# Two inverse roots in one GpSimd instruction, the negated rows of y moved to ScalarE, and new instruction orders on every engine

### What is the reference?

```python
# layer 0
h = relu(layernorm(x))
A = tanh((h @ h.T / (|h| |h|.T)) * b / 8) * 8
A = exp(A) * adj
x = x + (A / rowsum(A)) @ h @ W.T + bias
# layer 1
h = relu(layernorm(x))
P = softmax(l2norm(h) @ l2norm(y).T + (1 - adj) * -1e10)
x = x + 0.5 * (P @ y) + 0.5 * h
```

### What does the change do?

Three things. For the centred groups 1 to 4 one `pow` over both rows of `moments` gives 1/std and 1/length, where there were two instructions; it waits for both inputs, and readers of 1/std in these groups wait for it. The eight negations of y's high half go from VectorE to ScalarE, each with its own semaphore. All five tables of order are new. On ScalarE `split_y(0)` and `square_y(0)` now stand ahead of `copy_q0(1)`, on which the first scores wait; the copies `split_y(5..7)` stand among the weights of layer 1, and so do five of the negations.

```diff
 SCALAR_AT = dict(
-    weights=[10, 13, 14, 17, 19, 23, 24, 27, 35, 36, 42, 43, 45, 48, 49, 52, 68, 69, 70, 72, 73, 74, 75, 77, 78,
-        79, 80, 81, 82, 83, 84, 85],
+    weights=[12, 14, 17, 18, 20, 21, 27, 28, 34, 35, 40, 42, 45, 48, 49, 52, 68, 69, 70, 71, 75, 76, 78, 82, 83,
+        84, 85, 86, 87, 90, 91, 93],
...
-    copy_keys=[2, 8, 11, 15, 16, 34, 38, 41],
+    copy_keys=[4, 8, 10, 15, 22, 33, 39, 41],
     square_own=[0, None],
     make_q0=[1, None],
-    copy_q0=[3, 5],
-    split_q0=[4, 6],
+    copy_q0=[3, 7],
+    split_q0=[2, 9],
...
-    split_y=[28, 29, 31, 55, 59, 61, 62, 66],
-    square_y=[7, 9, 32, 57, 58, 60, 67, 76],
+    split_y=[5, 30, 57, 61, 66, 79, 80, 81],
+    negate_y=[23, 55, 59, 72, 73, 88, 89, 92],
+    square_y=[6, 11, 29, 58, 60, 62, 67, 77],
...
 VECTOR_AT = dict(
-    mask=[27, 40, 41, 42, 47, 52, 55, 63, 68, 74, 75, 78, 80, 82, 83, 86, 116, 119, 122, ...
+    mask=[25, 34, 43, 45, 52, 53, 59, 64, 69, 70, 74, 75, 76, 81, 82, 84, 108, 110, 113, ...
...
-    negate_y=[69, 71, 72, 98, 99, 102, 104, 114],
+    negate_y=[None, None, None, None, None, None, None, None],
...
 POOL_AT = dict(
-    rstd_x=[4, 5, 6, 7, 12, 13, 14, 15],
+    rstd_x=[6, None, None, None, None, 13, 14, 15],
     inv_own=[0, 1],
-    inv_x=[None, 3, 8, 10, 16, 21, 23, 24],
-    cast_yT=[2, 9, 11, 17, 18, 19, 20, 22],
+    inv_x=[None, 3, 10, 11, 12, 19, 20, 23],
+    cast_yT=[2, 4, 5, 7, 8, 9, 17, 18],
...
 DMA_AT = dict(
-    load_x=[None, 0, 1, 4, 5, 7, 8, 10],
-    load_adj=[6, 12, 13, 15, 16, 17, 19, 20],
-    load_w=[9],
-    load_y=[2, 3, 11, 14, 18, 21, 22, 23],
+    load_x=[None, 0, 2, 3, 4, 7, 8, 13],
+    load_adj=[6, 9, 15, 16, 17, 18, 19, 20],
+    load_w=[12],
+    load_y=[1, 5, 10, 11, 14, 21, 22, 23],
...
+        both = lambda g: g > 0 and centred(g)
+        rstd_done = lambda g: (x_inv, g) if both(g) else (x_rstd, count(lambda k: not both(k), g))
...
+            def negate_y(g):
+                act.wait_ge(y_hi, g + 1)
+                nc.scalar.activation(vals[1][:, 1, group(g), 0:D], vals[1][:, 0, group(g), 0:D], ACT.Copy,
+                                     scale=-1.0).then_inc(y_negated[g], 1)
...
             def inv_x(g):
-                pool.wait_ge(x_ss[g], 1)
-                inverse_root(roots[:, g, 1, :], moments[:, g, 1, :], x_inv)
+                if both(g):
+                    pool.wait_ge(x_var, g + 1)
+                    pool.wait_ge(x_ss[g], 1)
+                    inverse_root(roots[:, g, :, :], moments[:, g, :, :], x_inv)
+                else:
+                    pool.wait_ge(x_ss[g], 1)
+                    inverse_root(roots[:, g, 1, :], moments[:, g, 1, :], x_inv)
...
             def add_y(g):
-                pool.wait_ge(y_negated, count(rows_by_dma, g))
+                pool.wait_ge(y_negated[g], 1)
```

More of the change, by code:

```diff
@@ L43 @@
 TENSOR_AT = dict(
[L44 to L48, removed]
+    scores=[6, 7, 9, 11, 13, 14, 16, 17, 20, 21, 26, 29, 31, 32, 34, 36, 48, 49, 50, 51, 53, 56, 57, 59, 61, 63,
+        64, 67, 68, 70, 71, 74],
+    turn_keys=[2, 3, 5, 8, 10, 22, 25, 28],
+    spread_rows=[0],
+    turn_q0=[1, 4],
     turn_att=[40, 46],
@@ L51 @@
     turn_q1=[45, 52],
-    products=[13, 16, 17, 20, 22, 24, 27, 30, 32, 35, 37, 38, 39, 42, 43, 44, 53, 56, 59, 61, 64, 65, 68, 69,
-        71, 74, 75, 76, 77, 78, 79, 80],
+    products=[12, 15, 18, 19, 23, 24, 27, 30, 33, 35, 37, 38, 39, 42, 43, 44, 54, 55, 58, 60, 62, 65, 66, 69,
+        72, 73, 75, 76, 77, 78, 79, 80],
     keep_warm=[None, None, None, None],
@@ L57 @@
 SCALAR_AT = dict(
-    weights=[10, 13, 14, 17, 19, 23, 24, 27, 35, 36, 42, 43, 45, 48, 49, 52, 68, 69, 70, 72, 73, 74, 75, 77, 78,
-        79, 80, 81, 82, 83, 84, 85],
-    exps=[12, 18, 20, 21, 22, 25, 26, 37, 39, 40, 44, 46, 47, 50, 51, 53, None, None, None, None, None, None,
+    weights=[12, 14, 17, 18, 20, 21, 27, 28, 34, 35, 40, 42, 45, 48, 49, 52, 68, 69, 70, 71, 75, 76, 78, 82, 83,
+        84, 85, 86, 87, 90, 91, 93],
+    exps=[13, 16, 19, 24, 25, 26, 31, 37, 38, 43, 44, 46, 47, 50, 51, 53, None, None, None, None, None, None,
@@ L61 @@
         None, None, None, None, None, None, None, None, None, None],
     rectify_x=[None, None, None, None, None, None, None, None],
-    split_x=[None, None, None, None, None, None, 30, 33],
+    split_x=[None, None, None, None, None, None, 32, 36],
     square_x=[None, None, None, None, None, None, None, None],
-    copy_keys=[2, 8, 11, 15, 16, 34, 38, 41],
+    copy_keys=[4, 8, 10, 15, 22, 33, 39, 41],
     square_own=[0, None],
     make_q0=[1, None],
-    copy_q0=[3, 5],
-    split_q0=[4, 6],
+    copy_q0=[3, 7],
@@ L70 @@
+    split_q0=[2, 9],
     split_yT=[None, None, None, None, None, None, None, None],
     negate_yT=[None, None, None, None, None, None, None, None],
-    split_y=[28, 29, 31, 55, 59, 61, 62, 66],
-    square_y=[7, 9, 32, 57, 58, 60, 67, 76],
+    split_y=[5, 30, 57, 61, 66, 79, 80, 81],
+    negate_y=[23, 55, 59, 72, 73, 88, 89, 92],
+    square_y=[6, 11, 29, 58, 60, 62, 67, 77],
     copy_att=[54, 63],
     copy_att_T=[56, 65],
-    split_q1=[64, 71],
-    store=[None, 86],
+    split_q1=[64, 74],
@@ L78 @@
+    store=[None, 94],
 )
 VECTOR_AT = dict(
[L81 to L84, removed]
+    mask=[25, 34, 43, 45, 52, 53, 59, 64, 69, 70, 74, 75, 76, 81, 82, 84, 108, 110, 113, 115, 118, 119, 123,
+        125, 126, 127, 130, 131, 135, 136, 137, 141],
@@ L85 @@
+    low=[None, None, None, None, None, None, None, None, None, None, None, 79, 80, None, 83, 86, 111, 112, 116,
+        117, 120, 121, 124, 128, 129, 132, 133, 134, 138, 139, 140, 142],
     stats_own=[0, 2],
-    stats_x=[None, 5, 10, 15, 21, 32, 33, 38],
-    var_x=[12, 13, 19, 20, 34, 36, 37, 44],
+    stats_x=[None, 4, 9, 15, 18, 32, 42, 44],
+    var_x=[8, 14, 20, 21, 37, 40, 46, 47],
     shift_x=[None, None, None, None, None, None, None, None],
     centre_own=[1, 3],
-    centre_x=[None, 6, 14, 23, 24, None, None, None],
@@ L91 @@
[L91 to L100, removed]
+    centre_x=[None, 7, 11, 17, 22, None, None, None],
+    norm_x=[None, None, None, None, None, 48, 51, 54],
@@ L101 @@
+    square_own=[None, 6],
+    square_x=[None, 13, 28, 30, 36, 57, 60, 67],
+    ones_x=[26, 27, 38, 39, 56, None, None, None],
+    low_keys=[None, 16, 23, 29, 49, 58, None, None],
+    low_x=[None, None, None, None, None, None, 55, 63],
+    scale_x=[12, 24, 31, 35, 50, 62, 65, 68],
+    take_rows=[5],
+    make_q0=[None, 10],
+    low_q0=[19],
     square_y=[None, None, None, None, None, None, None, None],
-    max_y=[46, 66, 85, 97, 103, 105, 111, 136],
+    max_y=[41, 77, 78, 88, 97, 102, 103, 122],
@@ L103 @@
     low_yT=[None, None, None, None, None, None, None, None],
-    negate_yT=[58, 59, 70, 76, 77, 95, 96, 101],
+    negate_yT=[33, 61, 66, 71, 72, 73, 94, 98],
     low_y=[None, None, None, None, None, None, None, None],
-    negate_y=[69, 71, 72, 98, 99, 102, 104, 114],
[L107 to L116, removed]
@@ L117 @@
-    base_1=[153, 154],
-    finish=[155, 156],
+    negate_y=[None, None, None, None, None, None, None, None],
+    sum_1=[85, 96],
+    residual=[87, 100],
+    stats_1=[89, 101],
+    var_1=[91, 105],
+    centre_1=[90, 104],
+    square_1=[92, 106],
+    max_1=[93, 107],
+    make_q1=[95, 109],
+    low_q1=[99, 114],
+    half_1=[143, 144],
+    base_1=[145, 146],
+    finish=[147, 148],
 )
 POOL_AT = dict(
-    rstd_x=[4, 5, 6, 7, 12, 13, 14, 15],
+    rstd_x=[6, None, None, None, None, 13, 14, 15],
@@ L123 @@
     inv_own=[0, 1],
-    inv_x=[None, 3, 8, 10, 16, 21, 23, 24],
-    cast_yT=[2, 9, 11, 17, 18, 19, 20, 22],
-    add_yT=[25, 26, 31, 34, 35, 42, 46, 52],
-    add_y=[27, 28, 29, 37, 44, 45, 48, 49],
-    inv_y=[30, 32, 33, 38, 39, 47, 50, 51],
+    inv_x=[None, 3, 10, 11, 12, 19, 20, 23],
+    cast_yT=[2, 4, 5, 7, 8, 9, 17, 18],
+    add_yT=[21, 22, 24, 25, 26, 28, 37, 40],
+    add_y=[27, 33, 38, 39, 42, 45, 46, 47],
+    inv_y=[16, 29, 30, 31, 34, 41, 43, 44],
     low=[None, None, None, None, None, None, None, None, None, None, None, None, None, None, None, None, None,
@@ L130 @@
         None, None, None, None, None, None, None, None, None, None, None, None, None, None, None],
-    len_1=[36, 40],
-    rstd_1=[41, 43],
+    len_1=[32, 36],
+    rstd_1=[35, 48],
 )
 DMA_AT = dict(
-    load_x=[None, 0, 1, 4, 5, 7, 8, 10],
-    load_adj=[6, 12, 13, 15, 16, 17, 19, 20],
-    load_w=[9],
-    load_y=[2, 3, 11, 14, 18, 21, 22, 23],
+    load_x=[None, 0, 2, 3, 4, 7, 8, 13],
+    load_adj=[6, 9, 15, 16, 17, 18, 19, 20],
+    load_w=[12],
+    load_y=[1, 5, 10, 11, 14, 21, 22, 23],
@@ L256, in two_layers @@
         shift_col = sb("shift_col", [P, 1], F32)
-        neg_half = sb("neg_half", [P, 2 * GT], F32)
+        neg_half = sb("neg_half", [P, 2, GT], F32)
         ident = sb("ident", [P, P], F32)
@@ L268, in two_layers @@
         yT_added, yT_negated = by_group("yT_added", by_dma), by_group("yT_negated", by_dma)
-        y_added = by_group("y_added", rows_by_dma)
```

(18 more changed lines are left out.)

### Where does the old version spend its time?

The page is one execution under the profiler, slowest core; times in us unless marked ns, Lnnn a source line. Parts: engine busy times, 40 slices in busy tenths (PEclk is TensorE's granted clock), DMA queues, the critical chain, the costliest instruction groups (busy, mean ns, idle before and its releaser), DMA issues.

```text
span 117.6 us, 3222 instructions; the slowest of 8 cores (116.9 to 117.6 us)
## 1 busy us (share of the span) xinstructions
PE 102.9 (87%) x1018; PEld 85.1 (72%) x1018; DVE 103.0 (88%) x271; ACT 86.2 (73%) x212; POOL 58.1 (49%) x67
## 2 busy tenths in 40 slices
PE   0085999999999799999977978999999999999970
PEld 0054355849597699999977956899997958779970
DVE  0459999999799989879999868999999899999952
ACT  1544999999979999999999988969696544444000
POOL 5072684892191079999019492999980050000000
PEclk9999999999999999999999999999999999999998
DMA  3599999999999999999930774058995023000002
GB/s 56 97 249 309 289 241 264 248 284 204 331 346 342 235 305 293 257 223 143 113 42 0 109 89 30 0 45 56 79 66 36 3 6 45 0 0 6 0 0 89
DMA packets 13540, 16.26 MB, mean 138 GB/s; under 512 B 4947, under 2 KB 11476, under 8 KB 12500
## 3 DMA queue, kind: packets, MB, share of 16 engines
q1 hardware_dynamic: 6704, 12.78, 37.8%
q0 software_dynamic: 6528, 3.15, 28.4%
q10 hardware_dynamic: 292, 0.13, 0.4%
HBM read 18.94 MB, written 0.26 MB: 163 GB/s over the span
## 4 chain that ended last, share of the span: by engine, by line
PE 58%; DMA 14%; SPq 10%; issue 5%; DVE 5%; ACT 5%; DVEq 0%; ACTq 0%
DMA adj<-adjT 14%; PE O L494 9%; PE S L466 8%; PE O L499 8%; PE S L467 8%; PE S L468 8%; PE O L503 8%; PE O L501 8%; SPq L335 4%; SPq L341 2%; SPq L338 2%; DVE rows L739 2%; SPq L347 1%; PE T L425 1%; ACT wts L626 1%
## 5 line engine op out<-in xcount | busy, mean ns | idle before, releaser
L626 ACT ACTIVATE wts<-S,key_scale 128x256 f32<-128x256 f32 (+1 forms) x96 | 44.9, 569 | 12.4 <-PE S L468 7.7
L1059 POOL TENSOR_TENSOR roots<-moments,neg_half 128x4 f32<-128x4 f32 (+1 forms) x17 | 18.2, 1081 | 20.9 <-DVE squares_x L768 13.5
L867 DVE TENSOR_TENSOR wts<-adj,wts 128x1024 f32<-128x1024 f32 x22 | 26.5, 1221 | 2.3 <-ACT wts L633 1.4
L466 PE MATMUL S<-q_T,keys 128*128 128x256 f16 (+1 forms) x92 | 28.0, 305 | 0.5 <-ACT wts L626 0.5
L468 PE MATMUL S<-q_T,keys 128*128 128x256 f16 (+1 forms) x92 | 28.0, 305 | 0.0
L467 PE MATMUL S<-q_T,keys 128*128 128x256 f16 (+1 forms) x92 | 28.0, 305 | 0.0
L503 PE MATMUL O<-vals,wts_lo 128*128 128x129 f16 x160 | 27.9, 219 | 0.0
L499 PE MATMUL O<-vals,wts 128*128 128x129 f16 x160 | 27.9, 221 | 0.0
L501 PE MATMUL O<-vals,wts 128*128 128x128 f16 x160 | 27.8, 218 | 0.0
L1059 POOL TENSOR_TENSOR key_scale<-y_ss,neg_half 128x4 f32<-128x4 f32 x8 | 19.8, 2656 | 11.7 <-DVE y_ss L823 11.7
L873 DVE TENSOR_TENSOR wts_lo<-wts 128x1024 f16<-128x1024 f32 x20 | 23.9, 1220 | 0.3
(11 more groups left out here) (91 smaller groups left out, 131.3 us busy)
## 6 DMA issues: line engine op xcount, KB each, us to landing
adj<-adjT SPq DMA_DIRECT2D x8, 1024.0 KB, 16.4
y_rows<-y_keys SPq DMA_DIRECT2D x8, 256.0 KB, 9.1
keys<-yT POOLq DMA_DIRECT2D x16, 128.0 KB, 9.0
rows<-x_keys SPq DMA_DIRECT2D x7, 256.0 KB, 7.5
vals<-y_keys POOLq DMA_DIRECT2D x8, 128.0 KB, 8.5
out<-x_res SPq DMA_DIRECT2D x1, 192.0 KB, 2.0
x_res<-x_own SPq DMA_DIRECT2D x1, 128.0 KB, 3.6
x_res<-x_own SPq DMA_DIRECT2D x1, 64.0 KB, 2.1
```

The lines of the kernel that those rows point to most:

```text
L466: nc.tensor.matmul(o, k[:, 0, :], q[:, 0, :], start=True, stop=False)
L626: last = nc.scalar.activation(e[:, c], S[i % 2][:, c], ACT.Exp if layer else ACT.Tanh, scale=key_scale[layer][:, t0 + j:t0 + j + 1])
L867: nc.vector.tensor_tensor(tiles(wts[i % SLOTS]), a, tiles(e), ALU.mult).then_inc(wts_ready, 1)
L1059: nc.gpsimd.tensor_tensor(out_, in_, neg_half[:, 0:in_.shape[1]], ALU.pow).then_inc(ready, 1)
```

### How fast was the old version?

| | us |
|---|---|
| median of 3 runs | 118.08 (117.82 to 118.34) |
| the profiled execution: time | 119.16 |
| the profiled execution: span of the slowest core | 117.6 (all cores 116.9 to 117.6) |
| busy: TensorE, VectorE, ScalarE, GpSimd | 102.9, 103.0, 86.2, 58.1 |
| ScalarE busy in 0 to 15, 30 to 45, 45 to 60 us | 7.49, 14.34, 14.79 of 15 each |
| TensorE busy in 60 to 75, 90 to 105 us | 12.40, 15.00 of 15 each |
| ScalarE busy in 90 to 105 us | 7.88 of 15 |
| GpSimd: 17 inverse roots of x and of the own rows | 18.2, 1.08 each |
| DMA from GpSimd that adds y to its negative, issue to landing | 8.5 (median), 4.5 to 10.2 |

### What happened to the run time?

The kernel now needs 1.5% more time.

The changed kernel takes 119.93 us (median of 4 runs, 119.65 to 120.09) where the kernel before took 118.21 (117.82 to 118.40): ratio 1.0147, 95% interval 1.0112 to 1.0183. It is slower by 1.7 us.

What follows compares the result with a forecast made beforehand. Layer 0 was taken as bound by ScalarE and layer 1 by TensorE. The time before, plus a later start, less a gain mostly between the layers, gave 118.1 + 1.2 - 0.8 = 118.5 us, range 116.8 to 120.3.

Steps and rivals of the forecast that it cites:

- the likeliest case: Whole kernel: slower than before, chance 0.43, with the time put at 118.5 us.
- the gain of 0.8 us: Mostly between the layers: joined roots on GpSimd and negations taken off VectorE together save 0.8 us.
- the late start: Start of layer 0: y's copy and four squarings ahead of q's second copy delay tanh by about 1.2 us net.
- What bounds the kernel: Whole kernel: ScalarE's start, its layer 0 work, the passage between layers and TensorE's layer 1 add up to the time.
- the hand-over: Between ScalarE's layer 0 and TensorE's layer 1: a term of the time, where most of the 0.8 us gain was expected.
- Nothing charged for layer 1: Layer 1: three copies and five negations, some 5 us more on ScalarE, fit its rest and cost nothing.
- The way to the faster side: From 60 to 75 us: new orders close TensorE's 2.6 us idle, early y work absorbs the start; 116.6 us, faster 0.34.

### Why the prediction held in its sum and missed in its steps

The forecast was 118.5 us, 0.4 above the time before, in a range of 116.8 to 120.3, with slower the likeliest outcome. Measured were 119.93, 1.7 us slower. The direction and the range held; the likeliest case was a quarter of the loss. That the range held owes something to luck: the gain of 0.8 us was not there, less of the late start came through than was charged, one cost was not seen and another was put at nothing.

The main cause of the loss is the new orders of all engines, in layer 0 and in layer 1. On the slowest core the changed kernel ends layer 0's first half at 61.29 us and takes 53.68 more to its last matmul; the kernel with the old orders, roots joined and one wait moved, has 60.30 and 52.87 on its slowest: 1.0 us is lost in layer 0 and 0.8 in layer 1. Restoring the way to the first tanh and loading x of group 7 ahead of `adj` of group 1, with nothing else undone, took the ratio from 1.0147 to 1.0078. The rest, 0.8%, was not taken apart by a run. The traces show some of it: from the end of layer 0's first half to the last matmul the changed kernel takes 53.18 us on six cores and 53.6 to 53.7 on two, the kernel before 52.89 on all. In the old orders the joined roots cost 0.24% (0.08 to 0.40). Neither they nor the negations were undone within the new orders, so what each costs there is not shown.

- **What bounds the kernel.** It was said that the end is ScalarE's start, plus its layer 0, plus the hand-over, plus TensorE's layer 1. The later terms held: in the kernel before every core took 10.53 us for the hand-over and 52.89 from the end of layer 0's first half to the last matmul. The first two don't simply add. In the kernel before tanh began at 13.53 us on one core and at 15.29 on another, and their layer 0 ended its first half at 60.55 and 60.75: ScalarE's layer 0 took 45.2 to 46.9 us with its waits, and a later start met fewer of them. In the changed kernel it took 44.5 to 44.7 on the three cores that began last. With the early load in place it took 44.55 us on five cores, wherever tanh began between 16.1 and 16.7 us; there the rule holds.
- **The late start, +1.2 us.** The scores began late as forecast, at 12.54 us (median of the cores) for 11.25 in the kernel before and 10.80 in the old orders with the joined roots. Less came through than was charged: tanh began at 14.97, for 14.66 and 13.96, and layer 0's first half ended at 60.84, for 60.59 and 60.12, the late load included. The mechanism was wrong too. Blamed were y's copy and squares ahead of the copy of q on ScalarE; in the trace ScalarE had done with them and stood 0.77 us for q. What came late stood earlier in two other lists: VectorE squared the own rows only after a wait for x of group 1 and the sum with the bias (at 8.14 us, median of the cores, and at 6.54 in the kernel before), and TensorE turned two groups of keys ahead of the first scores. Undoing only TensorE's part and one place on VectorE left tanh at 15.3; undoing all of it, and nothing else, the kernel took 119.97 us.
- **The late load.** It was not in the prediction at all. The table of transfers was in the diff: x of group 7 had moved from right behind W to behind `adj` of group 1 and two more loads of y. Five cores waited 1.2 to 1.8 us for it, those that had started early. With the whole start restored all eight waited, 0.9 to 2.3 us, and with the load moved too none did.
- **The joined roots and lighter VectorE, -0.8 us.** This is the term that failed most: no row shows a gain. The join was priced as four instructions of 1.1 us saved; a joined root takes 1.65 us against 2.2 for two, and GpSimd has 1% of the chain that ended last. VectorE was to wait 0.7 us for roots; in the changed kernel it waits 1.8 us for them on every core (two waits, 0.5 of it for a joined root) and 0.7 for the root of layer 1's queries, where it waited 0.2. What the join costs is an input more to wait for: alone in the old order it made the kernel 3.06% slower, by one wait of 2.04 us and, on three cores, 3.4 us at half the granted clock behind it, and moving one instruction took 2.8 of that away. From layer 0's end to the first weights of layer 1, where the gain was expected, the changed kernel takes 10.53 us, as the kernel before.
- **Nothing charged for layer 1.** Charged was zero, for 3 us of rest in one stretch and 7 in the next. Measured were 0.3 us on every core and 0.4 to 0.5 more on two. The 0.3 is a stop of TensorE at about 76 us, where its new list has scores in place of products while ScalarE still holds the scores' buffer; this is read from the trace and was not tried. The rest, on those two, is the last add of y, issued behind a negation that stands between the last two weights; on the slowest core it lands 5.7 us after its issue, at 111.8, and TensorE stops for it:

```profile
111.52 0.22 PE L507 MATMUL O<-vals,wts_lo 128*128 128x129 f16 x1
112.08 0.22 PE L503 MATMUL O<-vals,wts 128*128 128x129 f16 x1 [0.34 <-DMA vals<-y_keys]
```

ScalarE's rest was not where the work went: with three of the negations 11 to 16 us earlier, in one block with three copies, TensorE lost 1.3 us and the kernel took 121.09 us. The five negations among the weights of layer 1 cost nothing in themselves on most cores: moved alone in the old orders they left six of eight at the 42.36 us from the first weights to the last matmul that the kernel before takes, and two at 42.52 and 42.78. That kernel took 121.27 us, 2.4% more, for two others between the layers and the adds on GpSimd's queue behind them: the hand-over took 1.4 us longer, and on two cores 1.1 to 1.5 more, at half the granted clock. Whether all eight would be free at the best places stays open.

The way to the faster side was that the new orders close the 2.6 us that TensorE idles from 60 to 75 us. They don't: it is busy 12.40 of 15 us there, before and after. (118.1 less 2.6 would also have been 115.5, not the 116.6 given.)

### What carries over to other kernels?

When all the lists of order are new, follow each engine's list to the first instruction of the bounding engine, and each transfer to its first reader; the named part of such a change may be its smallest term. Before two instructions are joined, find for each reader of the one result how old it was: if it was read right behind the other input, the join turns a free read into a wait, and everything behind that reader in an in-order list waits too. Look for a start's delay at the end of the stage and not at its start, as waits behind it can take it up. And undo two suspects together as well as singly: here neither alone gave a gain that the intervals show, and both together did.

### What did the runs show of the hardware?

- The same stop of TensorE was followed by a low clock on some cores and not on others. With the roots joined alone it was busy 0.66 to 1.27 of 3.00 us from 24 to 27 us on all cores; from about 27 us on the granted clock was 0.50 (1.2 GHz) for 3.4 us on three and 1.00 (2.4 GHz) on five. With the negations alone the clock fell at about 70 us on two cores, which lost 1.5 us more than the others by the end.
- `pow` on GpSimd grows with its columns: 0.70 us for 2, 1.10 for 4, 1.65 for 8 (128 partitions). Joining two of 4 columns saved 0.55 us of 2.2.
- The same root of 4 columns took 1.0 to 5.3 us in the kernel before. Its row, and that of the changed kernel:

```profile
L1059 POOL TENSOR_TENSOR key_scale<-y_ss,neg_half x8: 1006/2200/5332, 50.3 to 93.9; 128x4 f32<-128x4 f32 x8
```

```profile
L1071 POOL TENSOR_TENSOR key_scale<-y_ss,neg_half x8: 1006/1483/2592, 33.5 to 88.2; 128x4 f32<-128x4 f32 x8
```

The two longest (4.33 and 5.33 us) ran while VectorE was busy all but without a gap, on masks and low parts with two inputs each. The Trainium skill, "SBUF — State Buffer", section "SBUF: two separate sides", says that VectorE and GpSimd share a pair of ports as an exclusive lock, which VectorE also needs for an instruction with two inputs from that memory while GpSimd's reads it, and that the loser waits for the whole instruction. By that rule the trace agrees for these: 5.33 us against 1.01 for the same work. It is less plain for the one of 1.01 us, which overlapped a mask for 0.80 of it with neither longer than elsewhere. In the new orders the eight roots took less, 12.8 us for 19.8, and as GpSimd has 1% of the chain no gain from it is seen.
- The first fp32 scores ran at half their later rate: on core 7 of the kernel before four of them span 3.36 us, the next four 1.88, with the granted clock at 1.00 in both stretches. From the first scores to the first tanh it took 3.1 to 3.8 us there, and the scores themselves began between 10.35 and 11.53, so that the first tanh spread from 13.5 to 15.3 us.

```profile
11.53 3.36 PE L456 MATMUL S<-q_T,keys 128*128 128x512 f32 x4
...
15.16 1.88 PE L456 MATMUL S<-q_T,keys 128*128 128x512 f32 x4
```
